# A third array for the expert sums, with the adds taking the arrays in turn

### Which function is being tuned?

```python
logits = x @ gate_w.T                       # 2048 x 64
w, sel = top_k(softmax(logits), 8)          # 8 experts per token
w = w / sum(w)
# each expert takes its first CAP = 128 tokens
h   = silu(inp @ wg) * (inp @ wu)           # 64 experts, 128 x 512 -> 128 x 192
out = h @ wd                                # -> 128 x 512
y[token] += w * out[expert, slot]           # summed over a token's experts
x = layernorm(x + y)
```

### What does the change do?

A third array of sums is added. The adds of the first 28 pairs take the three arrays in turn: add number 2n + s goes to array (2n + s) mod 3. The last four pairs use the first two arrays, as before. The loops of VectorE, ScalarE and GpSimd now have a body of 12 pairs that runs twice, with the four pairs before and the four after it written out; before it was a body of four pairs that ran six times. The third array is cleared early by a copy of the second in device memory. At the end the third array is read first, once the first 28 pairs are done, then the second, then the first; for the first eight tiles TensorE sums the three in PSUM; for the others VectorE adds the third array to the second, and TensorE or VectorE in turn adds the first. The reads of the first array are now four at a time in flight where all eight were issued at once.

```diff
-        y_d = [nc.dram_tensor(f"y{s}_d", [T + P, D], F32, kind="Internal").ap() for s in range(2)]
+        y_d = [nc.dram_tensor(f"y{s}_d", [T + P, D], F32, kind="Internal").ap() for s in range(3)]
...
-        yodd = raw[:, 0:NT * D].rearrange("p (t d) -> p t d", t=NT)
-        ysum = raw[:, NT * D:2 * NT * D].rearrange("p (t d) -> p t d", t=NT)
+        ytwo, yone, ysum = (raw[:, n * NT * D:(n + 1) * NT * D].rearrange("p (t d) -> p t d", t=NT) for n in range(3))
...
-        added = sems("added", 2)
-
-        y_l, yo_l, stored = sems("y_l", NT // 2), sems("yo_l", 2), sem("stored")
+        added = sems("added", 3)
+
+        y_l, yo_l, stored = sems("y_l", NT // 4), sems("yo_l", 2), sem("stored")
...
+        def y_landed(eng, t):
+            eng.wait_ge(y_l[t // 2 % (NT // 4)], 16 * (t // (NT // 2) + 1))
+
+        def yo_landed(eng, y, t):
+            n = (2 - y) * (NT // OT) + t // OT
+            eng.wait_ge(yo_l[n % 2], 16 * (n // 2 + 1))
+
...
-        def before_add(q, s):
-
-            if isinstance(q, int) and q >= LASTQ:
-                return 0, 16 * (LASTQ + 2 * (q - LASTQ) + s)
-            return s, 16 * q
+
+
+        TURN = 3 * U
+        assert NP == 2 * U + 2 * TURN
+
+        def add_of(i, n, s):
+
+            if n < NP - U:
+                return (2 * n + s) % 3, 8 * i + (2 * n + s) // 3
+            done = [(2 * (NP - U) + 2 - y) // 3 for y in range(3)]
+            if n < NP - 1:
+                return s, done[s] + n - (NP - U)
+            return 0, done[0] + U - 1 + s
+
+        def adds_to(y):
+            return [sum(add_of(0, n, s)[0] == k for n in range(NP) for s in range(2)) for k in range(3)][y]
...
+            sp.wait_ge(init_d, 80)
+            sp.dma_start(y_d[2].rearrange("(n p) d -> p n d", p=P), y_d[1].rearrange("(n p) d -> p n d", p=P)).then_inc(init_d, 16)
...
-            sp.wait_ge(added[1], 16 * LASTQ)
-            sp.wait_ge(dn3_done, 2 * (NP - U))
-            for n in range(NT // OT):
-                if n >= 2:
-                    sp.wait_ge(yo_l[n % 2], 16 * (n // 2))
-                sp.dma_start(yodd[:, n * OT:(n + 1) * OT, :],
-                             y_d[1][n * OT * P:(n + 1) * OT * P, :].rearrange("(n p) d -> p n d", p=P)).then_inc(yo_l[n % 2], 16)
-
-            sp.wait_ge(added[0], before_add(NP - 1, 1)[1] + 16)
+            for y in (2, 1):
+                sp.wait_ge(added[y], 16 * adds_to(y))
+                sp.wait_ge(dn3_done, 2 * (NP - U) if y == 2 else 2 * (NP - 2))
+                for t in range(0, NT, OT):
+                    if y == 1 or t >= 2 * OT:
+                        yo_landed(sp, y, t - 2 * OT)
+                    n = t // OT
+                    sp.dma_start((ytwo if y == 2 else yone)[:, t:t + OT, :],
+                                 y_d[y][t * P:(t + OT) * P, :].rearrange("(n p) d -> p n d", p=P)).then_inc(yo_l[n % 2], 16)
+
+            sp.wait_ge(added[0], 16 * adds_to(0))
             for g in range(NT // 2):
+                if g >= NT // 4:
+                    y_landed(sp, 2 * g - NT // 2)
                 sp.dma_start(ysum[:, 2 * g:2 * g + 2, :],
-                             y_d[0][2 * g * P:2 * (g + 1) * P, :].rearrange("(n p) d -> p n d", p=P)).then_inc(y_l[g], 16)
+                             y_d[0][2 * g * P:2 * (g + 1) * P, :].rearrange("(n p) d -> p n d", p=P)).then_inc(y_l[g % (NT // 4)], 16)
 
             for t in range(NT):
                 sp.wait_ge(yn3_made, t + 1)
-                sp.dma_start(out_h[t * P:(t + 1) * P, :], yodd[:, t, :]).then_inc(stored, 16)
+                sp.dma_start(out_h[t * P:(t + 1) * P, :], ytwo[:, t, :]).then_inc(stored, 16)
...
             for t in range(PT):
-                pe.wait_ge(yo_l[t // OT % 2], 16 * (t // OT // 2 + 1))
-                nc.tensor.matmul(PB[t][:, :], ident, yodd[:, t, :], start=True, stop=False)
+                yo_landed(pe, 2, t)
+                nc.tensor.matmul(PB[t][:, :], ident, ytwo[:, t, :], start=True, stop=False)
             for t in range(PT):
-                pe.wait_ge(y_l[t // 2], 16)
+                yo_landed(pe, 1, t)
+                nc.tensor.matmul(PB[t][:, :], ident, yone[:, t, :], start=False, stop=False)
+            for t in range(PT):
+                y_landed(pe, t)
                 nc.tensor.matmul(PB[t][:, :], ident, ysum[:, t, :], start=False, stop=True).then_inc(sum_done, 1)
             for t in range(PT, NT, 2):
                 pe.wait_ge(yn3_made, t - PT + 1)
-                pe.wait_ge(yo_l[t // OT % 2], 16 * (t // OT // 2 + 1))
-                nc.tensor.matmul(PB[t - PT][:, :], ident, yodd[:, t, :], start=True, stop=False)
-                pe.wait_ge(y_l[t // 2], 16)
+                pe.wait_ge(ysum_made, t - PT + 1)
+                nc.tensor.matmul(PB[t - PT][:, :], ident, yone[:, t, :], start=True, stop=False)
...
-            def additions(q, u):
-
-                for s in range(2):
-                    y, n = before_add(q - U, s)
-                    wait_past(dve, added[y], n + 16)
+            def additions(i, n):
+                q, u = TURN * i + n, n % U
+                if n >= U:
+                    for s in range(2):
+                        y, m = add_of(i, n - U, s)
+                        dve.wait_ge(added[y], 16 * m + 16)
                 dve.wait_ge(tok_made, q + 1)
                 V.tensor_copy(idx4[:, u, :], idx3[:, u, :]).then_inc(idx4_made, 1)
...
-            for n in range(2):
-                dve.wait_ge(yo_l[n], 16 * (NT // OT // 2))
+            for t in range(PT, NT):
+                yo_landed(dve, 1, t)
+                V.tensor_tensor(yone[:, t, :], yone[:, t, :], ytwo[:, t, :], ALU.add).then_inc(ysum_made, 1)
             for t in range(NT + 2):
                 if t < NT and not on_pe(t):
-                    dve.wait_ge(y_l[t // 2], 16)
-                    V.tensor_tensor(ysum[:, t, :], ysum[:, t, :], yodd[:, t, :], ALU.add).then_inc(ysum_made, 1)
+                    y_landed(dve, t)
+                    dve.wait_ge(ysum_made, t - PT + 1)
+                    V.tensor_tensor(ysum[:, t, :], ysum[:, t, :], yone[:, t, :], ALU.add).then_inc(ysum_made, 1)
                 if 1 <= t <= NT:
                     if on_pe(t - 1):
                         dve.wait_ge(sum_done, t if t <= PT else PT + (t - 1 - PT) // 2 + 1)
                     else:
-                        dve.wait_ge(ysum_made, (t - 1 - PT) // 2 + 1)
+                        dve.wait_ge(ysum_made, NT - PT + (t - 1 - PT) // 2 + 1)
                     V.bn_stats(stF[:, t - 1, :], sum_of(t - 1)).then_inc(stF_made, 1)
...
                     act_.wait_ge(dn3_done, 2 * q + s + 1)
-                    y, n = before_add(q - 2, s)
-                    wait_past(act_, added[y], n + 16)
+                    if n >= 2:
+                        y, m = add_of(i, n - 2, s)
+                        act_.wait_ge(added[y], 16 * m + 16)
                     A.activation(obuf[:, u % 2, s, :], PB[5 + s][:, :], ACT.Copy, scale=wgt[:, u, s:s + 1]).then_inc(o_made, 1)
...
                     pool.wait_ge(o_made, 2 * q + s + 1)
-                    if isinstance(q, int) and q + s == 0:
+                    if static and n + s == 0:
+                        pool.wait_ge(init_d, 96)
                         for par_ in range(2):
                             pool.wait_ge(scaty[par_], 16 * tiles2[par_])
-                    y, n = before_add(q, s)
-                    wait_past(pool, added[y], n)
+                    y, m = add_of(i, n, s)
+                    wait_past(pool, added[y], 16 * m)
                     pool.sem_inc(dma_next, 1)
                     O.indirect_dma_start(y_d[y], bass.IndirectOffsetOnAxis(idx4[:, u, s:s + 1], 0), obuf[:, u % 2, s, :], None,
                                          bounds_check=T + P - 1, oob_is_err=True, compute_op=ALU.add).then_inc(added[y], 16)
...
-            for u in range(U):
-                pair(u, u, 0)
-            with pool.Fori(1, NP // U - 1) as i:
-                for u in range(U):
-                    pair(i * U + u, u, i)
-            for u in range(U):
-                pair(NP - U + u, u, NP // U - 1)
+            for n in range(U):
+                pair(0, n)
+            with pool.Fori(0, 2) as i:
+                for n in range(U, U + TURN):
+                    pair(i, n)
+            for n in range(NP - U, NP):
+                pair(0, n)
 
```

More of the change, by code:

```diff
@@ L352, in then @@
                 self.eng.wait_ge(self.s, self.k)
-        LASTQ = NP - 1
         OT = NT // 8
@@ L1148, in hidden, with pair @@
                                     PB[2 + s][:, FI + P:2 * FI], ALU.mult).then_inc(h_made, 1)
-            def pair(q, u, turn):
-                static = isinstance(q, int)
+            def pair(i, n):
+                static = isinstance(i, int)
+                q, u, turn = TURN * i + n, n % U, 3 * i + n // U
                 ch.clear()
@@ L1165, in pair @@
                 if not static or q + 1 < NP:
-                    additions(q + 1, (u + 1) % U)
+                    additions(i, n + 1)
```

(33 more changed lines are left out.)

### What does the profiler show before the change?

The page is one execution under the profiler, slowest core; times in us unless marked ns, Lnnn a source line. Parts: engine busy times, 40 slices in busy tenths (PEclk is TensorE's granted clock), DMA queues, the critical chain, the costliest instruction groups (busy, mean ns, idle before and its releaser), DMA issues.

```text
span 809.9 us, 12084 instructions
## 1 busy us (share of the span) xinstructions
PE 704.3 (87%) x3232; PEld 517.3 (64%) x3233; DVE 476.4 (59%) x1137; ACT 342.4 (42%) x492; POOL 455.2 (56%) x579
## 2 busy tenths in 40 slices
PE   5999999897839999999629999999999999988365
PEld 4778778676727888888518666666666666545122
DVE  5455345566625666666558777777677667654006
ACT  4233231333513333333315666666565545554105
POOL 1020323325322666676756777778888888887405
PEclk9999999999969999999859999999999999999768
DMA  9950400305156333343679999999999999999795
GB/s 358 371 213 0 156 2 27 131 7 202 66 193 210 121 109 129 128 133 124 226 258 328 320 292 315 283 292 305 307 307 288 308 296 303 314 296 248 135 336 229
DMA packets 80113, 175.43 MB, mean 217 GB/s; under 512 B 7624, under 2 KB 8142, under 8 KB 78544
## 3 DMA queue, kind: packets, MB, share of 16 engines
q1 hardware_dynamic: 60816, 125.78, 44.2%
q0 software_dynamic: 19264, 49.24, 24.1%
HBM read 130.54 MB, written 46.17 MB: 218 GB/s over the span
## 4 chain that ended last, share of the span: by engine, by line
PE 31%; DMA 22%; issue 18%; POOL 17%; DVE 7%; ACT 2%; POOLq 1%; SPq 0%; DVEq 0%; ACTq 0%
PE pb L575 11%; DMA y_d<-obuf,idx 10%; PE pb L790 5%; DMA y_d<-x1row,idx 5%; POOL gateT L1516 4%; PE pb L610 3%; POOL wgt L1525 3%; DMA raw<-y_d 3%; PE pb L700 2%; PE pb L816 2%; PE pb L813 2%; POOL y_d L1544 1%; DMA par<-par_h 1%; POOL chosen_d L1471 1%; PE pb L775 1%
## 5 line engine op out<-in xcount | busy, mean ns | idle before, releaser
L575 PE MATMUL pb<-parts 128*128 128x512 f32 x576 | 138.7, 397 | 13.5 <-ACT parts L1284 10.0
L1544 POOL DMA_INDIRECT y_d<-obuf,idx x64 | 108.2, 1690 | 45.0 <-issue 21.4
L575 PEld LDWEIGHTS pb<-parts 128*128 128x128 f32 x576 | 108.4, 191 | 36.7 <-ACT parts L1284 9.7
L700 PE MATMUL pb<-parts,z_hi 128*128 x456 | 112.9, 403 | 3.8 <-issue 2.6
L700 PEld LDWEIGHTS pb<-parts,z_hi 128*128 128x128 f32 x456 | 85.8, 191 | 25.1 <-issue 6.4
L1374 ACT ACTIVATE obuf<-pb,wgt 128x512 f32<-128x512 f32 x64 | 44.1, 688 | 107.0 <-DMA y_d<-obuf,idx 66.7
L1516 POOL DMA_INDIRECT gateT<-x_d,idx x48 | 65.4, 1363 | 25.5 <-issue 20.4
L813 PE MATMUL pb<-raw,hT 128*128 128x512 f32 x128 | 70.5, 632 | 2.6 <-ACT hT L1361 2.6
L816 PE MATMUL pb<-wrest,hT 64*128 64x512 f32 x128 | 71.8, 641 | 0.0
L790 PE MATMUL pb<-parts,x_r 128*128 128x384 f32 x256 | 55.7, 339 | 0.0
L1073 DVE TENSOR_TENSOR parts<-raw,z_hi 128x1536 f32 (+1 forms) x16 | 28.1, 1758 | 38.6 <-ACT z_hi L1345 38.6
(11 more groups left out here) (181 smaller groups left out, 1426.7 us busy)
## 6 DMA issues: line engine op xcount, KB each, us to landing
raw<-wffn_h SPq DMA_DIRECT2D x64, 768.0 KB, 8.2
raw<-wffn_h SPq DMA_DIRECT2D x32, 512.0 KB, 7.0
raw<-blocks_h SPq DMA_DIRECT2D x8, 1024.0 KB, 6.4
wrest<-wffn_h SPq DMA_DIRECT2D x32, 256.0 KB, 7.4
raw<-y_d SPq DMA_DIRECT2D x16, 512.0 KB, 7.3
xs_d<-z_raw SPq DMA_DIRECT2D x1, 4902.0 KB, 29.6
ubuf<-xs_d SPq DMA_DIRECT2D x19, 258.0 KB, 2.7
yT<-xs_d SPq DMA_DIRECT2D x19, 256.0 KB, 2.9
```

What stands on the lines that cost most here:

```text
L575: last = nc.tensor.matmul(bank[:, :], w[wp][:, k, m * P:(m + 1) * P], parts[:, bass.ds((b % 2) * BLOCK + xp + k * S, S)], start=(n + k == ...
L700: last = nc.tensor.matmul(bank[:, :], rows[xp][:, k * P:(k + 1) * P], parts[:, bass.ds(e * BLOCK + wp + k * D, D)], start=(n + k == 0), st ...
L1544: O.indirect_dma_start(y_d[y], bass.IndirectOffsetOnAxis(idx4[:, u, s:s + 1], 0), obuf[:, u % 2, s, :], None, bounds_check=T + P - 1, oob_ ...
```

### How long did it take before?

| what | value |
|---|---|
| time, median of 3 runs | 808.03 us (804.66 to 811.42) |
| the profiled execution, its own time | 811.7 us |
| its span | 809.9 us |
| PE busy | 704.3 us, 87% of the span |
| DVE, ACT, POOL busy | 476.4, 342.4, 455.2 us |
| DMA traffic | 175.43 MB, 217 GB/s in the mean |
| the indirect adds (line 1544), 64 | 108.2 us busy on POOL, 1,690 ns each |
| ACT waiting at line 1374 for an add to land | 66.7 us in 31 waits |

### What did the forecast say?

The prediction took two close limits in the pair loop: TensorE at 9.76 us a pair, and the chain over GpSimd and accumulating DMA at 10.23. 808 - 6 (turns) + 2 (read) = 804 us, range 794 to 814.

### Did it help?

The kernel now needs 1.0% more time.

| | before | with the change |
|---|---|---|
| time, median of 20 runs each | 807.64 us (796.57 to 811.84) | 813.32 us (807.78 to 820.52) |
| ratio to before | | 1.010, 95% interval 1.0079 to 1.0121 |
| profiled execution, its own time | 811.7 us | 814.46 us |
| its span | 809.9 us | 812.4 us |

The change makes the kernel slower, by 1.0% by the ratio. The medians are taken over all executions and the ratios leave out the slow ones (over 1.5% above the fastest of the same kernel), so that the two can differ: these medians alone lie 0.7% apart. The profiled execution of before lies some 4 us above its median, so that the two spans differ by less than the medians do. Single traces are read here for where time goes, and medians for how much.

A forecast was written before the change was run, and what follows sets the result against it.

The forecast's parts named there:

- the added read: At the end, reading the third array contends with the last weights and adds beyond 4.6 us free; charged 2 us.
- the gain of the turns: In the pair loop, an add waits for the one three back; 9.4 us over some 20 pairs, counted as 6.
- The copy: Early in the kernel, the copy that clears the third array was charged nothing.
- The strongest way to the other side: In the loop the DMA engines alone set the pace; nothing won, the read costs some 10.8 us, giving 819 us.

### Why was the prediction wrong?

The prediction said 804 us, 6 us won in the pair loop by the turns (the adds taking three arrays in turn) and 2 us lost to the added read. Measured were 813.3 us, 0.7% above the kernel before by the medians and 1.0% by the ratio. That is at the slow end of its range of 794 to 814 us, but on the other side of the kernel before.

**The step that failed is the gain of the turns.** It took the DMA pieces of 8.2 to 9.1 us in the chain of waits as a wait for the previous add that the third array would take away, and put the loop's excess over TensorE's 9.76 us a pair down to it. The runs showed no such gain: with only the turns undone, and third array, copy, read and loop bodies kept, the kernel took 814.3 us against 813.3. By the ratios that is 0.08%, give or take 0.56%, so that the 6 us (0.74%) lie outside. The kernel before shows why. GpSimd's timeline over two pairs (start, duration, instruction, idle time before it):

```profile
591.69 1.76 POOL L1544 DMA_INDIRECT y_d<-obuf,idx  x1 [0.80 <-issue]
593.76 1.56 POOL L1544 DMA_INDIRECT y_d<-obuf,idx  x1 [0.31 <-issue]
595.63 1.11 POOL L1516 DMA_INDIRECT yT<-x_d,idx  x1 [0.30 <-issue]
597.04 1.90 POOL L1516 DMA_INDIRECT yT<-x_d,idx  x1 [0.30 <-issue]
598.97 0.59 POOL L1525 TENSOR_TENSOR wgt<-ebase,gateT 128x1 f32<-128x1 f32 x1
...
601.41 1.65 POOL L1544 DMA_INDIRECT y_d<-obuf,idx  x1 [0.80 <-DMA y_d<-obuf,idx]
...
611.84 1.64 POOL L1544 DMA_INDIRECT y_d<-obuf,idx  x1 [0.80 <-issue]
```

A pair is one round of two adds (L1544), two gathers (L1516) and the router weights (L1525 and the line behind it), and GpSimd does it without a rest: 9.72 and 10.43 us from one round to the next. The gap ahead of the first add is 0.80 us whether it is put down to an add that landed or to issue. The wait for the landing ended inside a gap that is there anyway. The same shows in the sums. GpSimd's adds grouped from 490 to 730 us (busy, mean ns | idle before them and what ended it), the kernel before, then the changed one:

```profile
L1544 POOL DMA_INDIRECT y_d<-obuf,idx x45 | 76.6, 1702 | 25.8 <-issue 11.7 <-DMA y_d<-obuf,idx 7.4 <-ACT obuf L1374 5.7
```

```profile
L1579 POOL DMA_INDIRECT y_d<-obuf,idx x47 | 83.6, 1779 | 26.6 <-issue 24.2 <-ACT obuf L1407 1.6 <-DMA y_d<-obuf,idx 0.8
```

The wait for a landed add fell from 7.4 to 0.8 us, and the idle time before the adds stayed, 25.8 and 26.6 us. What sets the pace there is GpSimd's own serial work: of the 240 us it is busy for 195.2 in the kernel before, and gaps like these (0.80, 0.31, 0.30 and 0.30 us in every pair) make up most of the rest. When most of its work for the router weights was left out of the changed kernel, it took 803.7 us instead of 813.3. Leaving 29% of the weight bytes out instead won nothing (814.3 us), and leaving out both gave 791.3 us: the weight loads are a second limit close behind GpSimd.

A small gain of the turns is not ruled out. In the two kernels with work taken away the turns undone cost 4.5 us (fewer weight bytes, 0.74% give or take 0.63%) and 0.4 us (less work on GpSimd, 0.16% give or take 0.59%). An estimate from the mean of the three differences is 0.3%, or 2 to 3 us, with an interval that reaches to nothing.

**The read was charged with less than it seems to cost.** It was charged with 2 us and costs about 4: without it, and without the matmuls and sums that take it in, the changed kernel took 810.7 us, 0.49% less by the ratios. The interval of 0.1 to 0.9% does not rule out the 2 us. The forecast was right that the read would contend with the last adds. The rows of the second array could be asked for 7.2 us after the last add to it, against 5.1 us without the read.

**The loop body was left out of the sum.** The change has a body of 12 pairs on VectorE, ScalarE and GpSimd in place of four. With that body alone the kernel before became 0.50% slower (809.5 us, interval 0.21 to 0.79%), some 4 us. At the jump back VectorE stands for 4.5 to 6.9 us in all the kernels with the long body but one, where it was 3.5 us. Behind the stop of the changed kernel the pairs ran at TensorE's pace again, 9.9 and 9.6 us from round to round after 657 us. How the 4 us reach the end was not isolated.

**The copy was charged nothing.** Put alone into the kernel before it measured 0.34% with an interval from 0.02 to 0.66% (0.15% by the medians), and nothing in the trace waits for it. It may cost a little; this stays open.

**The strongest way to the other side** was that the DMA engines alone set the loop, so that nothing is won there, and that the read costs its 15.36 us less the 4.6 us that were free, some 10.8 us, which gave 819 us. That the turns win nothing that shows came out, and so did the direction, but the cause was another: with 29% of the weight bytes left out the kernel stayed at 814.3 us, so the DMA engines do not set the loop alone, and the read costs about 4 us.

The main cause of the measured outcome is thus that the turns win nothing that shows (814.3 us undone, 813.3 us with them), since GpSimd's own work and not the wait for an add sets the pace, while what the change brings with it costs: the third array's read 0.49% and the long loop body 0.50%. With the copy's 0.34% the parts come to 1.33% against the measured 1.00%. The intervals are wide enough for that, and so would be a gain of the turns of some 0.3%; the runs do not tell the two apart.

### What carries over to other kernels?

Before a wait is removed, ask whether the engine that waits is idle for longer there than at the same instruction when nobody is waited for; a piece in the chain of waits that ends inside a fixed gap of a busy engine is worth nothing. Look for the engine that repeats its round without a rest, even where its busy share is only 81%, as GpSimd's was here, and test it by taking work from it, not by taking a dependence away. Count what a change needs around it (a longer loop body, one more read near the end) with the same care as what it is for.

### What did the runs show of the hardware?

- A DMA share near 1 did not prove a limit. The share was 1.02 at 307 GB/s from 500 to 700 us in the changed kernel, and still 0.95 at 256 GB/s with 29% of the weight bytes left out and no time won. With GpSimd relieved as well it was 1.00 at 276 GB/s, while TensorE never idled.
- A loop body of 12 pairs gave VectorE a stop of 3.5 to 6.9 us at its jump back, where the longest stop at that instruction with the short body was 0.65 us. The last instruction queue carried 23 to 25 packets against 15 with the short body. This fits the Trainium skill, "Runtime: NRT & Kernel Launch", section "Instruction fetch mechanics": a taken branch to a target outside the pages that are loaded has to fetch it first. The trace agrees as far as it goes: the wait is put down to issue, and the packets rose.
- Behind the stop in the changed kernel TensorE had waited 2.5 us for VectorE, and the granted clock was 0.75 from 600 to 610 us and 0.74 from 610 to 620, which is a stretch at 1.2 GHz among 2.4. In the kernel before with only the long body the clock stayed at 1.00 after a stop of 4.83 us, for which TensorE had waited 1.29 us.
- GpSimd's instructions vary in length: in the kernel before the two gather issues of a pair took 1.11 and 1.04 us at 553.69 and 555.10 us, and 1.11 and 1.90 us at 595.63 and 597.04 us. The longer one began while this VectorE instruction ran, which reads two tensors of the on-chip buffer:

```profile
596.27 1.75 DVE L1073 TENSOR_TENSOR parts<-raw,yn_r 128x1536 f32 x1
```

VectorE's instruction ended at 598.02 us and the gather 0.92 us later. The Trainium skill, "GPSIMD Engine Reference", section "Specifications", says that GpSimd shares its interfaces to that buffer with VectorE and contends with VectorE instructions that have two inputs there; the trace agrees in this instance. No run here took the VectorE instruction away.
